# One task stream per engine for the whole program of a hybrid attention block

**Profiler page.** How to read it: one execution, slowest core, us unless ns; L and a number is a source line. 1 busy time by engine, 2 the same in 40 slices (tenths; PEclk the granted TensorE clock), 3 DMA queues, 4 the chain that set the end, 5 groups by cost and what they waited for, 6 DMA issues and landing times.

```text
span 879.7 us, 9067 instructions
## 1 busy us (share of the span) xinstructions
PE 784.9 (89%) x3026; PEld 429.4 (49%) x3026; DVE 619.7 (70%) x991; ACT 301.2 (34%) x553; POOL 475.6 (54%) x609
## 2 busy tenths in 40 slices
PE   3979989798989999566788899999999999999987
PEld 2334333233333333112367676667657765866576
DVE  3568999989999999998478735544553554256574
ACT  3442234152415122302557133402521242143364
POOL 3556778768774976554257225613541463166363
PEclk9999999999999999957899799999999999999999
DMA  9202000000000000000053000000000000000013
GB/s 318 91 5 90 1 0 1 0 1 1 0 1 0 1 0 1 0 1 1 0 204 125 14 1 1 2 0 1 1 1 1 0 1 1 1 1 1 0 66 126
DMA packets 10273, 23.29 MB, mean 26 GB/s; under 512 B 2930, under 2 KB 3954, under 8 KB 9204
## 3 DMA queue, kind: packets, MB, share of 16 engines
q1 hardware_dynamic: 10228, 22.72, 7.2%
HBM read 18.53 MB, written 4.19 MB: 26 GB/s over the span
## 4 chain that ended last, share of the span: by engine, by line
PE 52%; DVE 22%; issue 9%; POOL 8%; ACT 5%; SPq 2%; DMA 1%; DVEq 0%; POOLq 0%; ACTq 0%
DVE St L1174 8%; PE bank L486 6%; PE bank L531 6%; PE bank L487 6%; PE bank L488 6%; DVE bank L1070 5%; PE bank L773 5%; POOL AT L1434 3%; DVE xm L1073 3%; PE bank L750 3%; PE bank L595 2%; PE bank L683 2%; PE bank L684 2%; PE bank L763 2%; PE bank L501 2%
## 5 line engine op out<-in xcount | busy, mean ns | idle before, releaser
L1434 POOL TENSOR_TENSOR St<-St,rT 128x512 f32<-128x512 f32 x128 | 157.8, 1235 | 101.9 <-DVE St L1174 101.9
L1174 DVE TENSOR_TENSOR_SCAN St<-dT,bank 128x512 f32<-128x512 f32 x128 | 155.3, 1213 | 1.9
L1434 POOL TENSOR_TENSOR AT<-AT,c_causal 128x128 f32<-128x128 f32 x128 | 62.4, 518 | 117.4 <-ACT AT L800 116.5
L1434 POOL TENSOR_TENSOR xm<-xm,xnT 128x512 f32<-128x512 f32 x80 | 96.9, 1224 | 23.2 <-DVE xm L1073 23.2
L1070 DVE TENSOR_TENSOR bank<-bank,kT 128x512 f32<-128x512 f32 x128 | 86.3, 674 | 0.0
L800 ACT ACTIVATE AT<-bank,c_shrink 128x512 f32<-128x512 f32 (+3 forms) x128 | 55.3, 543 | 83.9 <-PE bank L750 83.9
L557 PE MATMUL bank<-loT,sel_row 128*128 128x512 f32 x96 | 52.8, 592 | 34.8 <-DVE St L1174 34.8
L1070 DVE TENSOR_TENSOR x<-bank,x 128x512 f32<-128x512 f32 x64 | 43.3, 684 | 39.1 <-PE bank L684 15.2
L1380 DVE TENSOR_SCALAR retT<-retT,gc 128x512 f32<-128x512 f32 x16 | 17.2, 1078 | 67.1 <-POOL gc L1434 67.1
L1073 DVE SCALAR_TENSOR_TENSOR xm<-bank,vecs,delta 128x512 f32<-128x512 f32 x80 | 55.6, 742 | 9.1 <-PE bank L501 9.0
L1434 POOL TENSOR_TENSOR loT<-AT,hiT 128x512 fp32r<-128x512 f32 x32 | 44.6, 1398 | 30.4 <-ACT hiT L800 30.4
(11 more groups left out here) (163 smaller groups left out, 1684.2 us busy)
## 6 DMA issues: line engine op xcount, KB each, us to landing
out<-x SPq DMA_DIRECT2D x4, 1024.0 KB, 4.3
x<-x_in SPq DMA_DIRECT2D x1, 2048.0 KB, 9.1
w_wx<-w_in_wx SPq DMA_DIRECT2D x1, 1280.0 KB, 8.1
x<-x_in SPq DMA_DIRECT2D x2, 512.0 KB, 3.9
x<-x_in SPq DMA_DIRECT2D x1, 1024.0 KB, 7.6
x<-w_in_wq SPq DMA_DIRECT2D x1, 1024.0 KB, 9.5
mish<-w_in_q_b SPq DMA_DIRECT2D x1, 1024.0 KB, 5.0
retT<-w_in_k_b SPq DMA_DIRECT2D x1, 1024.0 KB, 4.9
```

Source lines behind the costliest of these rows:

```text
L1174: nc.vector.tensor_tensor_scan(St[:, m % RING, 1:T + 1], dT[:, turn_of(i, m // DV), :], vb.bank(("vb", m, i))[:], 0.0, ALU.mult, ALU.add)\
L1434: nc.gpsimd.tensor_tensor(dst, a, b, op).then_inc(sig.sem, 1)
```

**Starting point.**

| what | before |
|---|---|
| median of the runs | 881.93 us |
| profiled execution, its own time | 881.59 us |
| its span in the trace | 879.7 us |
| TensorE (PE) busy | 784.9 us, 89% |
| VectorE (DVE) busy | 619.7 us, 70% |
| GpSimd (POOL) busy | 475.6 us, 54% |
| ScalarE (ACT) busy | 301.2 us, 34% |
| mean granted TensorE clock | 0.961 |

**Reference program.**

```python
x = x + attn_a(layernorm(x), ...)      # gated linear recurrence, 16 heads of 16x16
x = x + ffn(layernorm(x), ...)         # ternary weight
x = x + attn_b(layernorm(x), ...)      # retention, 8 heads of 64
x = x + ffn(layernorm(x), ...)         # the same ternary weight

# attn_a
delta = shifted - x
lr = tanh((x + delta * mu_x) @ Wx1)
mr, mw, mk, mv, mg = lr @ Wx2 + x_bias
r, k, v = (x + delta*mr) @ Wr, (x + delta*mk) @ Wk, (x + delta*mv) @ Wv
w = tanh((x + delta*mw) @ Ww_a) @ Ww_b + bw
g = tanh((x + delta*mg) @ Wg_a) @ Wg_b + bg
decay = exp(-exp(w))
# for every t:  o = r (S + bonus k v);  S = decay S + k v
o = layernorm(o) * ln_w + ln_b;  out = (o * g * sigmoid(g)) @ Wo

# ffn
out = layernorm(x) @ clip(round(w / mean|w|), -1, 1).T + bias

# attn_b
q, k = rotary(x @ Wq), rotary(x @ Wk)
ret = ((q @ k.T) * decay) @ v
out = (mish(x @ Wg) * groupnorm(ret)) @ Wo
```

**Modification.** Each engine gets one flat list of tasks for the whole program instead of loops by stage; the order is written out. Row norms now go through one shared order, NF1's rows 0 and 1 lie beside the recurrence of row 3, and NF2's row i lies beside the heads of row i+1.

```diff
-        vb = Order(psum[3:6])
-        front = Order([psum[n] for n in (6, 0, 1, 2)])
-        ffn_banks = ...   # 8 banks in rotation for each FFN
-        rb = Banks([psum[n] for n in (3, 4, 7, 0, 1, 2, 5, 6)])
+        vb = Order(psum[3:6])
+        front = Order([psum[n] for n in (6, 0, 1, 2)])
+        late = Order(psum[3:6] + [scan_sum], after_scan)
+        norms = [(NA, 0), (NA, 1), (NA, 2), (NA, 3), (NF1, 0), (NF1, 1), (NF1, 2), (NB, 0),
+                 (NF1, 3), (NB, 1), (NF2, 0), (NB, 2), (NF2, 1), (NB, 3), (NF2, 2), (NF2, 3)]
...
+STRIP = (0, 2, 1, 3)
             def spread(m, i):
-                hf, q, g = m // DV, m // 4, m % 4
-                dv = 4 * g + q % 4
+                hf, dv = m // DV, 4 * STRIP[m % 4] + m // 4 % 4
+                rows = (LO, UP)[dv // 8]
-                nc.tensor.matmul(dst[:], sel_row[:, dv % 8, :], vS(i, hf, dv // 8), start=True, stop=True).then_inc(vb_psum.sem, 1)
+                nc.tensor.matmul(dst[:], CA["sel_row"][rows, dv % 8, :], vT[turn_of(i, hf)][rows, :], start=True, stop=True)\
+                    .then_inc(vb_psum.sem, 1)
...
+            def project_low(i, chunks):       # MW and MG together, before two project() calls of 128 columns
+                for c in chunks:
+                    for j in range(2):
+                        mm = nc.tensor.matmul(dst[(LO, UP)[j], :], WA["ab_a"][:, c, j * R:(j + 1) * R], xm[s % 3][:, c, :],
+                                              start=(c == 0), stop=(c == CC - 1))
...
+            def scores(p, jt, i):
+                dst = [late.open(pe, ("sc", p, jt, e, i), at_copied, i, sc_no(p, jt, e)) for e in range(2)]
...
+            transpose_chunk(0, 0); transpose_chunk(1, 0); ...
+            mix(3, 1, 2); spread(20, 1); spread(21, 1); project_out(0, 0); project_low(2, (0, 1)); spread(22, 1); spread(23, 1)
+            project_low(2, (2, 3)); mix(4, 0, 2); head_sums(4, 1); center(0, 1); project_out(1, 0); spread(24, 1); spread(25, 1)
...
+            center(1, 3)
+            variance(1, 3); project_out(0, 3); project_out(1, 3); project_out(2, 3); project_out(3, 3)
+            unit_transposes(NF1, 0, 0, 2); unit_transposes(NF1, 0, 1, 2); unit_product(NF1, 0, 2); unit_product(NF1, 1, 2)
+            unit_transposes(NF1, 1, 0, 2); unit_transposes(NF1, 1, 1, 2); unit_product(NF1, 2, 2); unit_product(NF1, 3, 2)
+            transpose_b(0, 0); transpose_b(1, 0); transpose_b(2, 0); transpose_b(3, 0); qk(0, 0, 0); unit_transposes(NF1, 0, 0, 3)
+            unit_transposes(NF1, 0, 1, 3); unit_product(NF1, 0, 3); ...
+            retain(0, 3, 1); unit_transposes(NF2, 0, 0, 0)
+            unit_transposes(NF2, 0, 1, 0); qk(2, 0, 1); qk(2, 1, 1); scores(1, 0, 1); ...
```

The FFN's split activations had two value buffers and whole-row halves; now there is one pair for half a row:

```diff
+        f_hi = sbb("f_hi", [P, CC, T // 2], F32R)
+        f_lo = sbb("f_lo", [P, CC, T // 2], F32R)
+        f_val = sbb("f_val", [P, CC, T // 2])
             def unit(norm, u, c, i):
+                    elif before:
+                        act.wait_ge(before[0].out_psum.sem, before[0].out_psum.at(before[1], 2 * before[2] + 2))
```

On ScalarE, the gate becomes one `Silu` (before: two activations and a product on VectorE), the high and low halves of v and the scaling by `ln_w`, `ln_b` are gone (the latter folded into two VectorE products), and the FFN norms that VectorE applied are applied here. The retention's weights are split in eight halves, high on ScalarE, low on GpSimd, during row 3:

```diff
-            def v_low(hf, i):          # VectorE, 4 products of 64x512 a row
-            def gate(hf, i):           # VectorE
-            def split_b(m):            # VectorE, 128x2048 copy and subtraction, x4
+            def weight_hi(m):
+                nc.scalar.activation(WB[n][0][:, cs, :], raw[:], ACT.Copy).then_inc(b_hi, 1)
+            def weight_lo(m):
+                nc.gpsimd.tensor_tensor(WB[n][1][:, cs, :], raw[:], WB[n][0][:, cs, :].bitcast(F32), ALU.subtract).then_inc(b_lo, 1)
             def times_rstd(hf, i):
-                tensor_tensor(oc, oc, sq, ALU.mult, on_ready)
+                stt(oc, oc, V["lnw"][:, 0:1], front.bank(("var", hf, i))[:], ALU.mult, ALU.mult, on_ready)
             def times_gate(hf, i):
-                stt(g, oc, 0.5, g, ALU.mult, ALU.mult, og_ready)
+                stt(g, oc, V["lnb"][:, 0:1], g, ALU.add, ALU.mult, og_ready)
```

More of the change, by code:

```diff
@@ L41, with __init__, at @@
 class Signal:
-    def __init__(self, ctx, nc, name, per, started):
+    def __init__(self, ctx, nc, name, per):
         self.sem = ctx.enter_context(nc.semaphore(name))
         self.per = per
[L48 to L57, removed]
-        return i * self.per + k
[L61 to L89, removed]
+    def at(self, i, k):
+        assert i >= 0 and 1 <= k <= self.per, (i, k, self.per)
+        return i * self.per + k
 class Order:
-    def __init__(self, banks):
-        self.banks, self.groups, self.place = banks, [], {}
+    def __init__(self, banks, held=()):
+        self.banks, self.groups, self.place = banks, list(held), {}
     def bank(self, key):
@@ L251, in hybrid_block, with split_of, unit_before @@
         F_lo = {n: signal(s + "_lo", 4) for n, s in ((NF1, "f1"), (NF2, "f2"))}
+        units = [(norm, i, u) for norm in (NF1, NF2) for i in range(B) for u in range(2)]
+        def split_of(norm, i, u):
+            return (hiT, loT) if (norm, i, u) == units[-1] else (f_hi, f_lo)
+        def unit_before(norm, i, u):
+            n = units.index((norm, i, u)) - 1
+            return units[n] if n >= 0 else None
         xn_ready = signal("xn_ready", CC)
@@ L326, in hybrid_block, with half_weight @@
         lr_no = {MK: 2, MV: 4, MR: 6, MW: 8, MG: 10}
[L328 to L342, removed]
-        rb = Banks([psum[n] for n in (3, 4, 7, 0, 1, 2, 5, 6)])
[L345 to L349, removed]
         def sc_no(p, jt, e):
             return 2 * (p * TT + jt) + e + 1
[L354 to L373, removed]
         wmean = St[:, 1, 1:P + 1]
-        wq_raw, sel_raw = x[:, 3 * TT:4 * TT, :], x[:, 2 * TT:2 * TT + 2, :]
+        wq_raw = x[:, 3 * TT:4 * TT, :]
         bias_raw, two_raw = St[0:2, 0, 1:T + 1], kT[0][:, 0, 0:P]
-        n_loads = len(CA) + 10
+        n_loads = len(CA) + 6
+        b_consts = ("shrink", "causal", "pair_mean")
+        b_loads = len(b_consts) + 2
+        def half_weight(m):
+            return ("q_b", "k_b", "v_b", "g_b")[m // 2], slice(m % 2 * 2, m % 2 * 2 + 2)
         block = ctx.enter_context(nc.Block())
@@ new lines, in _ @@
+            for n in ("wk", "wv"):
+                load(WA[n][:], weights[n], wkv_loaded)
+            for n in ("ab_a", "ab_b", "wr"):
+                load(WA[n][:], weights[n], loaded)
+            for n in CA:
+                load(CA[n][:], consts[n], loaded)
+            load(WA["wo_a"][:], weights["wo_a"], loaded)
+            load(bias_raw, ffn_bias.rearrange("(a n) -> a n", a=1).to_broadcast([2, H]), loaded)
+            load(two_raw, consts["two_rows"], loaded)
+            load(x[:, TT:2 * TT, :], rows_of(x_in, 1), x_loaded[1])
@@ new lines, in _ @@
+            load(wq_raw, weights["wq"], wq_loaded)
+            load(x[:, 2 * TT:3 * TT, :], rows_of(x_in, 2), x_loaded[2])
+            sp.wait_ge(wq_ready, 1)
+            load(x[:, 3 * TT:, :], rows_of(x_in, 3), x_loaded[3])
+            sp.wait_ge(proj_psum.sem, proj_psum.at(B - 1, 8))
+            sp.wait_ge(lowb_psum.sem, lowb_psum.at(B - 1, 4))
+            for m in range(8):
+                n, cs = half_weight(m)
+                if m:
+                    sp.wait_ge(b_lo, m)
+                load(raw[:], weights[n][:, cs, :], raw_loaded)
+                sp.wait_ge(raw_loaded, 16 * (m + 1))
@@ new lines, in _, with grow_pair @@
+            sp.wait_ge(NA.out_psum.sem, NA.out_psum.at(B - 1, TT))
+            sp.wait_ge(state_ready.sem, state_ready.at(B - 1, N_STEPS))
+            for n in ("cos", "sin"):
+                load(CB[n][:], consts[n], rot_loaded)
+            for n in b_consts:
+                load(CB[n][:], consts[n], b_loaded)
+            load(grow_of[:], consts["grow"][:, 0:2, :], b_loaded)
+            load(wo_b[:], weights["o_b"], b_loaded)
+            def grow_pair(p, i):
+                pair = i * PAIRS + p
+                sp.wait_ge(ret_ready.sem, pair - 1)
+                sp.dma_start(grow_of[:, p % 2, :], consts["grow"][:, p, :]).then_inc(grow_loaded[p % 2], 16)
@@ new lines, in store @@
+            def store(i, tiles):
+                sp.wait_ge(NF2.x_added.sem, NF2.x_added.at(i, tiles.stop))
+                sp.dma_start(rows_of(out, i)[:, tiles, :], x[:, i * TT + tiles.start:i * TT + tiles.stop, :]).then_inc(x_stored, 16)
+            for i in range(B):
+                for p in range(PAIRS):
+                    if i or p >= 2:
+                        grow_pair(p, i)
+                if i:
+                    store(i - 1, slice(0, TT))
+            store(B - 1, slice(0, 2))
@@ new lines, in mix @@
+            def mix(s, k, i):
+                n = ORDER[s]
+                dst = [front.open(pe, ("mus", s, c, i), dm_ready, i, s * CC + c + 1) for c in (2 * k, 2 * k + 1)]
+                if i == 0:
+                    pe.wait_ge(wx2_loaded, 16)
+                pe.wait_ge(lr_ready.sem, lr_ready.at(i, lr_no[n]))
+                for e in range(2):
+                    c, rows = 2 * k + e, (LO, UP)[e]
```

(192 more changed lines are left out.)

1499 lines of the change are left out of this document (623 added, 876 removed).

**Predicted.** The prediction took VectorE to bound the recurrence, with TensorE close behind, and TensorE to bound the second block. It summed 882 - 8 (recurrence) - 20 (before the heads) + 14 (score waits) = 868 us, range 838 to 890.

**Outcome.** The edit cost 4.8% of the run time.

The changed kernel takes 924.44 us (median of two runs, 922.5 and 926.38), against 881.93 us before: 1.0485 times as long, 95% interval 1.0442 to 1.0527. The profiled execution took 922.5 us with a span of 920.7 us.

A forecast was written before the change was run, and what follows sets the result against it.

The forecast's parts named there:

- VectorE bounds the recurrence, it sheds 20 us and takes in 12, so it ends 8 us earlier: First block's recurrence: VectorE loses 20 us of work, takes in about 12 of norms and first-FFN additions, ending 8 us earlier.
- TensorE's dearer spreads: Recurrence: fp32 spreads on 64 rows, laid in pairs, cost TensorE some 4 us more a row net, fitting its idle time.
- The slow way that the forecast had named: Recurrence: spreads don't overlap in pairs, TensorE becomes the limit; with score waits 905 us; chance of over 2% slower 0.11.
- 20 us saved between the recurrence and the heads: Between recurrence and heads: half the first FFN and VectorE's weight splitting (about 14 us) leave; 20 us saved instead of 35.
- a single pair of split buffers: Between recurrence and heads: the remaining FFN's four half rows run one after another, so 20 us are saved, not 35.
- Laying FFN rows between the heads hides nothing; score waits cost 14 us: Second block's heads: TensorE is full, so only pipeline filling is hidden; four score banks cost 0.9 us a group, 14 us.

**Why the prediction was wrong.**

**The cause of the outcome.** The forecast was 868 us, range 838 to 890; the kernel took 924.44. It went up by 42.5 us from 881.93, through three details of the rewrite. First, the spread of v: two fp32 products on half the rows in place of fp32r products on all of them. With spreads of the old cost on TensorE the kernel took 902.4 us, 22 us less by the ratios to the kernel before. Second, the heads: their scores, sums and means share four PSUM banks instead of eight; with one rotation of eight the kernel took 901.4 us, 22 us less. Third, VectorE's order at the start: statistics of later rows and the quantising of the FFN weight ahead of products that TensorE waits for; with the old order it took 914.2 us, 10 us less. With the banks, the early order and fp32r spreads at once it took 873.1 us, 0.9% under the kernel before. The three sum to 54 us, more than the loss, because the rest of the change gained about 9 us. That gain was measured with the low half of v left out; the 16 small products that make it took VectorE 11 us in the kernel before, so it is not shown that a kernel that keeps it and has cheap spreads would gain.

**"VectorE bounds the recurrence, it sheds 20 us and takes in 12, so it ends 8 us earlier": wrong, by 25 us.** The last scan ended at 435.6 us instead of 418.9 (the recurrence starts at 71.0 us in the trace before, not at 40 as the forecast read it). What VectorE shed was sized well: over the four rows its busy time fell from 331.9 to 325.0 us, 6.9 where 8 were forecast. The step that failed was the next one, that TensorE's dearer spreads, some 4 us a row net, would fit its idle time. The size was near in rows 1 and 2 (86.9 to 90.0 and 83.3 to 87.3 busy us; in row 0 it was 82.2 to 93.2, with 10 more passes of the r projection behind the first scan), but row 1 could have become 87 us long, and TensorE's 90 us did not fit in it. Work added to the second engine has to be held against the bound as the change lowers it, not against the old one. With the spreads back at their cost TensorE was busy 82.0 us and the row took 86.8. Rows 1 and 2 thus gained 1.8 and 0.4 us, where with spreads of the old cost they gain 8.1 and 7.5; row 0 became 98.3 us long instead of 90.7; and row 3 grew by 8.5 us with half of the FFN in it. The start, of which the prediction said nothing, lost 2.8 us up to the first scan and part of row 0 behind it.

The slow way that the forecast had named, 905 us, was that spreads don't overlap in pairs and TensorE becomes the limit. TensorE became the limit although they did overlap. Each fp32 product stands in the trace as two instructions, called passes here; of the spreads' 128 pairs of passes 102 start within 0.05 us of each other, 0.007 us as a rule. A pair (four passes), and the product behind it:

```profile
184.79 1.13 PE L467 MATMUL bank<-vT,c_sel_row 64*128 64x512 f32 x4
185.85 1.50 PE L403 MATMUL bank<-xm,w_wx 128*64 128x512 f32 x3
```

Two products in a pair take 1.05 us, and a spread without a partner takes 1.05 as well, so half the rows alone save nothing. Two fp32r products on 128 rows take about 0.47 at the spacing of a long run of them. The Trainium skill, "TensorE: Matmul & The Clock Gate", section "Why this matters for your kernels", has matmuls on distinct row groups run concurrently, starting at most 4 ns apart; the trace agrees on the overlap, with 6 to 7 ns between these. The price is the data type's: with the same pairs on 64 rows made fp32r the kernel took 904.3 us, 20 us less. Eight fp32 products of 128x512 took 6.97 us (40.03 to 47.00 us), 0.87 each, where fp32r ones follow each other every 0.233 us. The Trainium skill, "FP8 and Floating Point Precision", section "TensorE Precision Notes", says that true FP32 makes four passes through the array; here, with two instructions in the trace, it costs 3.7 times the fp32r product.

**"20 us saved between the recurrence and the heads": wrong, by 12 to 16 us.** From the last scan to the end of the first retention row the kernels took 162.9 and 159.0 us; with eight banks, so without the score waits in that row, 154.4 us. The reason given for discounting, a single pair of split buffers, is borne out by the trace but was too mildly priced: half a row takes 10.1 us (its transposes start at 458.0 us, the next half's at 468.1), a whole row took 10.0 us before. So the two rows left took as long as four had (72.9 against 75.1 us from the last scan to the last FFN product). TensorE works 49.9 of 72.7 us there, at a mean granted clock of 0.74 (0.89 before): the clock fell from 2.4 to 1.2 GHz at 435.6 us, some 3 us into an idle stretch of 4.6 us, and stayed there for 17 us, in which TensorE idled again for 0.98, 1.3 and 4.3 us:

```profile
436.88 1.94 PE L480 MATMUL bank<-St,c_sel_col 128*32 128x512 f32 x8 [4.59 <-POOL St L1236]
439.80 2.04 PE L491 MATMUL bank<-bv,c_head_center 128*128 128x512 f32 x2 [0.98 <-DVE bv L959]
443.11 2.05 PE L496 MATMUL bank<-tmp,c_head_mean 128*128 128x512 f32 x2 [1.26 <-ACT tmp L737]
449.46 8.70 PE L502 MATMUL bank<-w_wo_a,sg 128*128 128x512 f32 x16 [4.30 <-DVE sg L962]
457.99 1.04 PE L512 MATMUL bank<-ident,xh 128*128 128x128 f32 x8
468.11 1.04 PE L512 MATMUL bank<-ident,xh 128*128 128x128 f32 x8
```

No run had a second pair of buffers, so how much of the gap they would close, and how much is the clock's, stays open.

**"Laying FFN rows between the heads hides nothing; score waits cost 14 us": right in mechanism, undersized.** A row of the second FFN cost 10.0 us by itself and 11.0 us between the heads. The waits of the third and fourth pair of scores were there, 0.81 and 0.24 us of idle in each group, as the copies' 3.46 us against the scores' 2.5 foretold. But the term was 0.9 us a group, and giving the heads one rotation of eight banks brought 5.4 us a row, 1.35 us a group, 22 us in the kernel and not 14: the pieces of a broken run also lose overlap at their edges (2.43 us in one run, 4.0 us in three pieces, of which 1.05 idle). The Trainium skill, "TensorEngine Tiling (Array Packing)", section "PSUM Bottleneck", warns that tiling speeds up TensorE but not the evacuation of PSUM; this is that case, scores in row pairs (2.5 us for eight) against copies on one engine (3.46 us), and the trace agrees.

**What was left out: the end.** The forecast's sum had nothing for spreading the second FFN over the heads. Its last row, kept for the end, took 29.0 us from the last output product, with TensorE busy 13.8: norm, transposes, split and product of one row follow each other with nothing beside them. TensorE's clock was at 1.2 GHz for 13.65 us of them, from 896.4 us on, after it had stood idle since the last output product ended at 891.8. Before, four rows took 50.3 us; less three at 10.0 us, 20.3 us are left for the last row and all filling. The difference, 8.7 us, and 1.0 us for each of the three rows between the heads make 11.7 us that stood in no term.

**What to carry to other kernels.**

Where two engines stand at 87 and 90 us of a 95 us row, work taken off the first is worth only the distance to the second, and anything that the same change puts on the second comes off that; state both engines' new sums before a gain is booked. Interleaving stages gained nothing here where TensorE was full in both (an FFN row cost 11.0 us between the heads, 10.0 by itself), and it spent shared buffers: give the tightest producer and consumer pair (here scores and copies) its full rotation of banks even if other groups must then share the order. In a hand-written order, first place what the limiting engine waits for; statistics of later rows and the quantising of a later stage's weight cost 10 us when they stood ahead of it.

**What the runs showed of the hardware.**

Products on 64 rows and on 128 rows in turn cost more than each by itself. An fp32 product stands in the trace as two instructions, here called its passes. In row 1 of the recurrence after the change, those of 128-row products follow each other every 0.43 us; the last before a pair of 64-row products takes 0.52 us, the pair's two steps 0.53 and 0.52, and the first pass behind it up to 0.53. A gap from start to start in the trace does not charge this to the spreads; taking the spreads' cost from the whole row (90.0 busy us, 82.0 with single fp32r products on 128 rows) does.

Spreads as an fp32r product on 128 rows (902.4 us) and as row pairs of fp32r on 64 (904.3 us) made no difference that the intervals separate, and neither does TensorE's busy time in row 1, 82.0 and 82.9 us. In both VectorE was busy for 84 us of that row of 87 to 88, so this case can't say what the pairing of fp32r products is worth where TensorE is the limit.
